# TensorE's down product five units behind the gate and up products instead of four

## The edit

In TensorE's program the down product of unit u-5 stands behind the gate and up products of unit u, where that of unit u-4 stood. The first such place is empty, and behind the loop one down product more is made before the shared expert's down product. The programs of the other engines, the buffers and the semaphores are as before.

```diff
                     gate_up_after_shared(j)
                 else:
                     gate_up(1, j, False)
-                down(0, j, True)
+                if j > 0:
+                    down(0, j - 1, True)
             with pe.Fori(2, PAIRS // 2) as i:
                 for j in range(SLOTS):
                     gate_up(i, j, False)
-                    down(i - 1, j, False)
+                    if j == 0:
+                        down(i - 2, SLOTS - 1, False)
+                    else:
+                        down(i - 1, j - 1, False)
+            down(PAIRS // 2 - 2, SLOTS - 1, False)
```

## What the kernel has to compute

```python
h = einsum('bct,bcd->bdt', x, cond_w[itok])              # 1024 tokens x 256
logits = h @ gate_w.T
W = scatter(softmax(top_k(logits, 8)))                   # 1024 x 64
gate, up = split(einsum('nh,eih->nei', h, gu_w))
inter_w = silu(gate) * up * W[:, :, None]
out = einsum('nei,ehi->nh', inter_w, dp_w)
out = out + sigmoid(h @ sh_gate1_w.T) * (silu(h @ sh_gate_w.T) * (h @ sh_up_w.T)) @ sh_down_w.T
return x + out
```

## Baseline

| | before |
|---|---|
| median of 3 runs | 288.31 us |
| profiled execution | 288.17 us |
| its span | 286.6 us |
| TensorE matmuls busy | 281.0 us (98%) |
| VectorE busy | 185.5 us (65%) |
| ScalarE busy | 117.7 us (41%) |
| GpSimd busy | 109.6 us (38%) |
| silu (L359, ScalarE), mean | 598 ns |
| silu times up (L511, VectorE), mean | 688 ns |
| `dp_hi` (L352, ScalarE), mean | 419 ns |
| routing multiply (L313, GpSimd), mean | 1637 ns |
| ScalarE's `dp_hi` waiting for TensorE's down product | 48.3 us in 30 waits |
| TensorE's granted clock | 1.0 of full speed in the whole span |

### One profiled run, no edit

The page is one execution under the profiler, slowest core; times in us unless marked ns, Lnnn a source line. Parts: engine busy times, 40 slices in busy tenths (PEclk is TensorE's granted clock), DMA queues, the critical chain, the costliest instruction groups (busy, mean ns, idle before and its releaser), DMA issues.

```text
span 286.6 us, 4459 instructions
## 1 busy us (share of the span) xinstructions
PE 281.0 (98%) x1264; PEld 232.6 (81%) x1264; DVE 185.5 (65%) x261; ACT 117.7 (41%) x219; POOL 109.6 (38%) x75
## 2 busy tenths in 40 slices
PE   7999999999999999999999999999999999999995
PEld 7878878788888888888888888888888888888883
DVE  1778588866676567665756576666656666566553
ACT  2768545243434442334334433343344334443340
POOL 2000496433443344334443444344433443344330
PEclk9999999999999999999999999999999999999999
DMA  4621598454442334444333444444243444433004
GB/s 113 219 81 59 165 301 221 122 128 128 120 105 89 100 100 126 128 128 128 95 106 77 115 118 128 128 128 109 84 111 93 115 128 128 128 91 89 3 0 146
DMA packets 17696, 33.55 MB, mean 117 GB/s; under 512 B 2746, under 2 KB 8378, under 8 KB 17692
## 3 DMA queue, kind: packets, MB, share of 16 engines
q1 hardware_dynamic: 17644, 33.37, 41.4%
q0 software_dynamic: 48, 0.13, 0.2%
HBM read 32.18 MB, written 1.31 MB: 117 GB/s over the span
## 4 chain that ended last, share of the span: by engine, by line
PE 91%; DMA 3%; ACT 2%; DVE 1%; issue 1%; POOL 0%; SPq 0%; DVEq 0%; POOLq 0%
PE acc L649 10%; PE acc L651 10%; PE acc L650 10%; PE gate_ps L651 10%; PE gate_ps L650 10%; PE gate_ps L649 10%; PE up_ps L651 10%; PE up_ps L650 10%; PE up_ps L649 9%; PE acc L661 1%; DMA gathered<-in_cond_w,table_row 1%; DMA route_bc<-routing_dram 1%; DMA itok_sb<-in_itok 1%; DMA routing_dram<-route_t 1%; DVE inter_lo L517 1%
## 5 line engine op out<-in xcount | busy, mean ns | idle before, releaser
L313 POOL TENSOR_TENSOR inter<-inter,route_bc 128x512 f32<-128x512 f32 x64 | 104.6, 1637 | 164.3 <-DVE inter L511 134.8
L511 DVE TENSOR_TENSOR inter<-silu_sb,up_ps 128x512 f32<-128x512 f32 x64 | 44.0, 688 | 72.4 <-PE up_ps L651 69.1
L359 ACT ACTIVATE silu_sb<-gate_ps 128x512 f32<-128x512 f32 x64 | 38.2, 598 | 99.8 <-PE gate_ps L651 99.8
L517 DVE TENSOR_TENSOR inter_lo<-inter,inter_hi 128x512 fp32r<-128x512 f32 x64 | 76.2, 1193 | 0.2 <-ACT inter_hi L366 0.2
L649 PE MATMUL acc<-inter_hi,dp_hi 128*128 128x512 f32 x128 | 50.0, 391 | 0.1
L649 PE MATMUL gate_ps<-h_hi,gu_hi 128*128 128x512 f32 x128 | 50.0, 391 | 0.0
L649 PE MATMUL up_ps<-h_hi,gu_hi 128*128 128x512 f32 x128 | 49.9, 390 | 0.0
L651 PE MATMUL acc<-inter_hi,dp_lo 128*128 128x512 f32 x128 | 49.8, 389 | 0.0
L650 PE MATMUL acc<-inter_lo,dp_hi 128*128 128x512 f32 x128 | 49.8, 389 | 0.0
L651 PE MATMUL gate_ps<-h_hi,gu_lo 128*128 128x512 f32 x128 | 49.8, 389 | 0.0
L650 PE MATMUL gate_ps<-h_lo,gu_hi 128*128 128x512 f32 x128 | 49.8, 389 | 0.0
(11 more groups left out here) (79 smaller groups left out, 200.9 us busy)
## 6 DMA issues: line engine op xcount, KB each, us to landing
route_bc<-routing_dram SPq DMA_DIRECT2D x60, 256.0 KB, 3.9
gu_raw<-in_gu_w SPq DMA_DIRECT2D x32, 256.0 KB, 3.4
dp_raw<-in_dp_w SPq DMA_DIRECT2D x32, 128.0 KB, 2.1
x_sb<-in_x SPq DMA_DIRECT2D x2, 512.0 KB, 3.8
route_bc<-routing_dram SPq DMA_DIRECT2D x8, 128.0 KB, 2.9
xt_sb<-in_x_t SPq DMA_DIRECT2D x1, 1024.0 KB, 7.7
out_t<-out_sb SPq DMA_DIRECT2D x3, 256.0 KB, 2.0
routing_dram<-route_t SPq DMA_DIRECT2D x2, 130.0 KB
```

The source lines that it names most:

```text
L313: pool.tensor_tensor(inter[:, j, :], inter[:, j, :], route_bc[:, s, half * HALF:(half + 1) * HALF], ALU.mult).then_inc(weighted, 1)
L359: act.activation(silu_sb[:, j % 2, :], gate_ps[:, j % 2, :], ACT.Silu).then_inc(silu_done, 1)
L511: dve.tensor_tensor(inter[:, j, :], silu_sb[:, j % 2, :], up_ps[:, j % 2, :], ALU.mult).then_inc(gated, 1)
L517: dve.tensor_tensor(inter_lo[:, j, :], inter[:, j, :], inter_hi[:, j, :].bitcast(f32), ALU.subtract).then_inc(inter_ready, 1)
```

## Timing with the edit

The edit hardly moved the run time (-0.3%).

The changed kernel takes 287.38 us (median of 6 executions, 287.27 to 287.74) against 288.36 us (median of 6, 288.12 to 288.67) for the kernel before: ratio 0.997, 95% interval 0.996 to 0.998. It is 1.0 us faster.

What follows compares the result with a forecast made beforehand. The prediction took TensorE to bound the kernel at 4.08 us a unit. From 288.3 us it subtracted 0.3 for one wait at the start, giving 288.0, then allowed a few tenths back: 288.1 us, range 287.6 to 288.9.

Steps and rivals of the forecast that it cites:

- no change as the likeliest case: Whole kernel: time within 0.2% of the kernel before, chance 0.76; faster by over 0.2% 0.13, slower 0.11.
- TensorE bounds the kernel, and only waits of its own can be gained: TensorE's gapless matmuls, 4.08 us a unit: reordering gains only where TensorE waited for a down product's operand.
- The one such wait at the start is worth 0.3 us: At the start, a weight load stood 0.53 us for inter's low part; about 0.3 us reached the matmuls.
- One unit more of distance covers it: At the start: delaying the down product one more unit removes the wait for inter's low part, gaining about 0.3 us.
- A few tenths may be given back at the start: At the start, where GpSimd is behind: perhaps a few tenths of a us lost once, making 288.0 into 288.1 us.
- The chain from the freed dp_hi to gu_lo takes 2.6 us of 4.08, and 1.4 us are spare: ScalarE and VectorE, after a down product ends: gu_lo still arrives in time, so the loop stays 4.08 us a unit.
- At the end nothing changes: Kernel end: the down products stand in the same place before the shared expert's, so no time is gained or lost.
- The way to the other side: gu_lo starts after GpSimd's multiply, 298 us: Loop: gu_lo stretches, TensorE waits some 0.35 us once in two units, adding 10 us; slower overall had chance 0.11.

Runs made afterwards that it cites:

- run 18: Not a follow-up run: "run" is a verb here, both kernels run 18 matmuls a unit in 4.08 us.
- second trace of the changed kernel: The changed kernel run again with nothing changed, for another trace: 287.36 us against 288.21 us for the kernel before, ratio 0.9971.
- second trace of the kernel before: The kernel before run again with nothing changed, for another trace and the spread of its times: 288.45 us against 288.32 us, ratio 1.0004.

## Afterwards

### Why the prediction was wrong

The measured cause first. In the kernel before TensorE waited twice near the start, at about 37 us and at about 54 us, both times at the first matmul of a down product and for VectorE's low part of inter (`inter_lo`). The two waits lost 0.68 us in one trace and 1.07 us in another, and they are the whole difference between the traced executions: the changed kernel with no wait has a span of 285.9 us, the kernel before with both 287.0 us. An execution of the kernel before near its median has a span of 286.8 us, between its two traces. With five units of distance only in the first twelve units with a down product the kernel took 287.77 us against 288.32 us, with a new wait of 0.30 us at the switch back to four; with five only from unit 16 on it took 288.34 us, like the kernel before.

The direction of the number was foreseen, the size was not: 288.1 us was said, with no change as the likeliest case, and 287.38 us was measured, below the range that began at 287.6 us.

- *TensorE bounds the kernel, and only waits of its own can be gained.* Right. Both kernels run 18 matmuls a unit in 4.08 us.
- *The one such wait at the start is worth 0.3 us.* This is the step that failed, twice. It counted one wait where there were two. The list of who waited for whom in the first trace of the kernel before had this row (us in total, times, longest):

```profile
PEld acc L649 <- DVE inter_lo L517: 1.0, 2, 0.5
```

TensorE's weight loads had waited for `inter_lo` twice, and only the stretch from 27.5 to 44.5 us was looked at, so the second wait, at 54 us, was missed. And the first was sized by one execution and too low even for it: the 0.3 us fit the distance to the waiting matmul alone (0.49 - 0.23 = 0.26 us), but the next matmul came 0.1 us late too. It cost 0.37 us in that trace, and 0.56, 0.55 and 0.44 us in three later ones with the same order up to there (the kernel before again, with the shared expert's split moved behind the loop, and with five units of distance from unit 16 on). Of about 1.0 us that was to be gained 0.3 us was counted.
- *One unit more of distance covers it.* Right, with room. In the second trace of the changed kernel the low part that TensorE had waited for is ready at 37.55 us, and its down product starts at 39.81 us.
- *A few tenths may be given back at the start.* Right as a mechanism and wrong for the median. TensorE's wait for the low part of the gate and up weights (`gu_lo`) exists in the changed kernel: 0.45 us in the trace of an execution of 287.74 us, none in the trace of one of 287.38 us, which is the median. Subtracting it from the gain made the likeliest case too slow.
- *The chain from the freed dp_hi to gu_lo takes 2.6 us of 4.08, and 1.4 us are spare.* Right in the loop: 125.67 - 123.15 = 2.52 us, 1.56 us spare. Near the start it left out two links on VectorE. One is the split of the shared expert's intermediate, once, behind unit 7: from the start of `dp_hi` to the end of `gu_lo` it is then 3.59 us (second trace) or 4.03 us (first trace) instead of 2.32 us, and in the second trace TensorE's matmul starts 3.83 us behind the start of `dp_hi`. The other is `dp_lo`, which hides beside silu in the loop: it took 0.94 us in the first trace, where GpSimd had its routing rows at 48.08 us and was still multiplying, and 0.42 us in the second, where it had them at 46.07 us. That is how the wait at 53.7 us comes and goes; it is read from the traces. With the split moved behind the loop that wait was not in the trace, but the median did not move (287.37 us), and the traced execution had a wait of 1.02 us at 46 us behind a `dp_lo` of 2.93 us.
- *At the end nothing changes.* Right: from the start of the last matmul to the end of the span it is 3.71 us in the second traces of both kernels.
- *The way to the other side: gu_lo starts after GpSimd's multiply, 298 us.* It did not occur in the loop. `gu_lo` starts at 124.98 and the multiply at 125.14, the same 0.16 us ahead as before.

On the causes behind the two waits. The first follows GpSimd: it had its routing rows at 33.79, 33.89, 33.95 and 33.97 us in the four traces with the old order there, and the waiting matmul started 3.59 to 3.61 us later in each, with GpSimd's multiply, `inter_hi` and an `inter_lo` of 1.54 or 1.55 us in between. So when the routing rows land sets the size of the first wait. The runs did not move the rows, so this stays a reading, in four traces. Of the second, the cause at 54 us is supported by a run: with the shared expert's split moved behind the loop the kernel before had no wait there, and took 288.01 us against 288.21 us (ratio 0.9989, 0.9980 to 0.9998). It is not the only one. In one trace with the old order and the split in its old place the second wait fell at 46.2 us, behind a `dp_lo` of 4.01 us, and none at 54 us. Common to all of them is that VectorE is late near the start where its operations meet GpSimd's.

VectorE's `inter_lo` takes 1.54 to 1.79 us beside GpSimd's multiply against 0.68 us without. The Trainium skill, page "SBUF — State Buffer", section "Who interferes with whom", says that a VectorE instruction with two inputs in SBUF contends with a GpSimd instruction that reads SBUF, that the ports they share are an exclusive lock, and that the order of issue decides who blocks. The traces agree: in the second trace of the kernel before `inter_lo` (two such inputs) starts at 52.58 us, 0.36 us behind a multiply that ends at 53.82 us, and ends at 54.37 us, while silu times up, with one input in PSUM, takes 0.67 to 0.69 us at every place. That rule of the Trainium skill fits the halved `dp_lo` too, 953 to 468 ns, which freed 15 us of VectorE and, in the loop, nothing of the time.

Why the routing rows land earlier in one execution than in another was not tried.

### What to carry to other kernels

When the engine that sets the end is busy for 98% of the span, list each of its waits by time over the whole span before pricing a change of order, and check that the number found is the number that the list of waits gives; here the missed one was nearly half of what the waits cost (0.31 of 0.68 us, 0.52 of 1.07 us). More distance between producer and consumer pays only where the consumer has ever waited: in 48 of 60 units it was worth nothing (288.34 against 288.32 us), and nearly the whole 1.0 us lies in the first twelve. One trace is one execution, and where a wait hangs on when a transfer lands, its size differs between executions by a good part of what the change is worth (0.68 and 1.07 us in two traces of one kernel): subtract the waits from the span, and the rest agrees (285.8 to 286.0 us in eight traces), which tells a wait from a change of pace.

### What the runs showed of the hardware

After a wait the first matmul takes 0.33 to 0.34 us to the next one instead of 0.227 us, at every one of these places, so a wait costs 0.1 us more than the distance to the matmul that waited shows. From the end of the `inter_lo` that it waited for to TensorE's matmul it is 0.05 to 0.06 us, from the end of `gu_lo` 0.13 us (53.55 to 53.68). A VectorE operation can stand through several GpSimd operations that follow each other without a pause: one `dp_lo` took 4.01 us and one 3.40 us, against 0.42 us alone. TensorE's granted clock was 0.998 to 1.0 of full speed in every execution, whether it had waits or not.
